# Two early loads of x issued later, and two small VectorE operations put earlier in the last batches of a graph-attention kernel

### Which function is being tuned?

```python
h = jnp.maximum(_layernorm(x, axis=-1), 0.0)
q = split_heads(h @ Wq.T); k = split_heads(h @ Wk.T); v = split_heads(h @ Wv.T)
a = jnp.einsum('bhnd,bhmd->bhnm', q, k) * scale + (adj + adj)[:, None]
row_nonzero = jnp.any(a != 0, axis=-1, keepdims=True)
a = jnp.where(row_nonzero, a, -jnp.inf)
p = jax.nn.softmax(a, axis=-1)          # NaN rows become 0
o = jnp.einsum('bhnm,bhmd->bhnd', p, v).transpose(0, 2, 1, 3).reshape(B, N, D)
x = x + o @ Wo.T
```

### What does the change do?

The load of x for batches 8 and 9, which SyncE issued in its step -2, moves to the end of its step -1. There it stands behind the store of the row statistics of batches 6 and 7 and behind their spread load, which waits until that store has landed. In the step function the x loads move from the first place to the last. The load of x for batches 10 and 11, which ScalarE issued before the exponentials of batch 0, moves behind them, in front of its part of the normalisation of batch 0. In the `finish` of VectorE the reciprocals of the second half of batch 126 (`u`) and the operation that follows them move in front of the bias of the first half of batch 127 (`v`). No operation is added or taken away.

```diff
@@ pairs_loaded
-    first = {-4: 6, -2: 8, 1: 12, 3: 14, 4: 16, 5: 18, 7: 20}
+    first = {-4: 6, -1: 8, 1: 12, 3: 14, 4: 16, 5: 18, 7: 20}
@@ SyncE, step
-                if t.number < 0:
-                    for b in pairs_loaded(t):
-                        load_x(b)
                 ramp = t.number is not None and 0 <= t.number < 12
...
                     for q in pairs_turned(t):
                         if q.within(B):
                             load_spread(q)
+                if t.number < 0:
+
+                    for b in pairs_loaded(t):
+                        load_x(b)
@@ ScalarE, before its steps
             save_v(b0)
 
-            load_x(b0 + 10)
             exponentials(b0, (0, 1))
...
             exponentials(b0, (3,))
             save_qk(b2, 1, bank_b)
 
+            load_x(b0 + 10)
             normalise_last(b0)
@@ VectorE, finish
                 residual(u3)
+                reciprocals(u, 1)
+                live_rows_only(u, 1)
                 bias_inputs(v, 0)
                 biased_max(v, 0)
-                reciprocals(u, 1)
-                live_rows_only(u, 1)
                 biased_max(v, 1)
```

### What does the profiler show before the change?

How to read it: one execution, slowest core, us unless ns; L and a number is a source line. 1 busy time by engine, 2 the same in 40 slices (tenths; PEclk the granted TensorE clock), 3 DMA queues, 4 the chain that set the end, 5 groups by cost and what they waited for, 6 DMA issues and landing times.

```text
span 1737.5 us, 46381 instructions
## 1 busy us (share of the span) xinstructions
PE 1720.8 (99%) x14916; PEld 1412.6 (81%) x14916; DVE 1452.4 (84%) x5774; ACT 1300.6 (75%) x5348; POOL 921.3 (53%) x1028
## 2 busy tenths in 40 slices
PE   9899999999999999999999999999999999999998
PEld 8788888888888888888888888888888888888886
DVE  6899778888888888888888888888888888888877
ACT  5877667777777777777777777777777777777776
POOL 4766545555555555555555555555555555555332
PEclk9999999999999999999999999999999999999999
DMA  7577546566666566566665665666656666656443
GB/s 216 139 188 207 165 138 185 160 177 190 162 177 189 156 184 178 165 181 167 172 190 167 173 188 158 179 177 170 184 161 175 193 165 172 191 149 167 132 137 98
DMA packets 216196, 296.34 MB, mean 171 GB/s; under 512 B 57360, under 2 KB 78096, under 8 KB 215952
## 3 DMA queue, kind: packets, MB, share of 16 engines
q1 hardware_dynamic: 181472, 229.13, 47.2%
q10 hardware_dynamic: 34480, 64.24, 13.2%
HBM read 127.40 MB, written 33.68 MB: 93 GB/s over the span
## 4 chain that ended last, share of the span: by engine, by line
PE 95%; DMA 1%; ACT 1%; SPq 1%; POOL 1%; DVE 0%; issue 0%; ACTq 0%; DVEq 0%; POOLq 0%
PE bank_a L496 13%; PE bank_a L497 13%; PE bank_a L498 13%; PE bank_c L496 8%; PE quad L512 8%; PE bank_o L555 7%; PE bank_c L497 7%; PE bank_b L498 7%; PE bank_b L497 7%; PE bank_b L496 7%; PE bank_c L498 7%; ACT pr L745 1%; DMA spread<-row_stats 1%; DMA xs<-in_x 0%; SPq L424 0%; SPq L419 0%
## 5 line engine op out<-in xcount | busy, mean ns | idle before, releaser
L1205 POOL TENSOR_TENSOR pr<-pr,inv_live 128x512 f32<-128x512 f32 x381 | 452.3, 1201 | 751.7 <-DVE inv_live L1011 751.4
L745 ACT ACTIVATE pr<-a,negmax 128x128 f32<-128x128 f32 x2032 | 789.4, 393 | 2.8 <-DVE negmax L1041 1.6
L1041 DVE CUSTOM_DVE_ANT_0 a<-quad,adj 128x128 f32<-128x128 f32 x2032 | 444.7, 284 | 3.5 <-PE quad L512 3.0
L1024 DVE STREAM_TRANSPOSE blocks<-pr 128x1024 f32<-128x1024 f32 x252 | 313.6, 1244 | 125.2 <-issue 107.9
L745 ACT ACTIVATION_READ_ACCUMULATOR pr<-a,negmax 128x1 f32 x2032 | 388.7, 191 | 0.0
L1050 DVE TENSOR_REDUCE absmax<-a 128x8 f32<-128x1024 f32 x254 | 308.2, 1214 | 0.0
L799 ACT CAST o_hi<-bank_o 128x512 fp32r<-128x512 f32 x126 | 73.8, 586 | 244.1 <-PE bank_o L555 244.1
L496 PE MATMUL bank_c<-w_hi_v,h_hi 128*128 128x512 f32 x512 | 216.9, 424 | 0.1
L497 PE MATMUL bank_c<-w_lo_v,h_hi 128*128 128x512 f32 x512 | 203.9, 398 | 0.0
L498 PE MATMUL bank_c<-w_hi_v,h_lo 128*128 128x512 f32 x512 | 200.3, 391 | 0.0
L496 PE MATMUL bank_a<-w_hi_o,o_hi 128*128 128x512 f32 x500 | 194.9, 390 | 0.4 <-DVE o_lo L987 0.4
(11 more groups left out here) (127 smaller groups left out, 3180.6 us busy)
## 6 DMA issues: line engine op xcount, KB each, us to landing
prT<-blocks SPq DMA_DIRECT2D x2004, 64.0 KB, 2.7
xTs<-in_xT SPq DMA_DIRECT2D x62, 512.0 KB, 4.2
rows<-in_x ACTq DMA_DIRECT2D x124, 256.0 KB, 3.9
out<-rows SPq DMA_DIRECT2D x124, 256.0 KB, 4.7
xs<-in_x ACTq DMA_DIRECT2D x59, 512.0 KB, 4.9
spread<-row_stats SPq DMA_DIRECT2D x62, 256.0 KB, 4.5
adjs<-in_adj SPq DMA_DIRECT2D x64, 128.0 KB, 3.8
xs<-in_x SPq DMA_DIRECT2D x5, 512.0 KB, 7.6
```

What stands on the lines that cost most here:

```text
L745: last = nc.scalar.activation(probs_of(b)[:, i, :], scores_of(b)[:, i, :], ACT.Exp, bias=negmax[:, b.parity, i:i + 1], scale=-1.0, accum_o ...
L1024: nc.vector.transpose(blocks[b.parity][:, :, heads, :].rearrange("p j h q -> p h j q"), pr[:, heads, :].rearrange("p h (j m) -> p h j m", ...
L1041: last = nc.vector.tensor_tensor_reduce(out=scores_of(b)[:, i, :], in0=quad[r][:, c, :], in1=adj2[:, b.parity, :], scale=-SCALE, scalar=3. ...
L1205: nc.gpsimd.tensor_tensor(probs_of(b)[:, heads, :], probs_of(b)[:, heads, :], inv_live[:, b.parity, heads].unsqueeze(2).to_broadcast([P, K ...
```

### How fast was the old version?

| | |
|---|---|
| time, median of 3 runs | 1733.94 us (1733.09 to 1735.51) |
| the profiled execution: its time, its span | 1739.3 us, 1737.5 us |
| TensorE busy (matmuls) | 1720.8 us, 99% of the span |
| VectorE, ScalarE, GpSimd busy | 1452.4, 1300.6, 921.3 us |
| chain that ended last | 95% TensorE, 1% each DMA, ScalarE, GpSimd and SyncE's issuing |
| a load of x by SyncE (512 KB), median from issue to landing | 7.6 us (5 of them) |
| a load of x by ScalarE (512 KB), median | 4.9 us (59 of them) |
| a spread load (256 KB), median | 4.5 us (62 of them) |

### What did the forecast say?

TensorE was taken to bound the kernel; 2.7 us from the start chain plus 1.3 us of slow clock made 4.0 us, with 0 at the end, giving 1730.0 us, range 1726.5 to 1733.3 us.

### Faster or slower?

New time over old: 1.0021, so close to no change.

The changed kernel takes 1738.09 us (median of 11 runs, 1735.90 to 1739.48), the kernel before on the same chip 1733.91 us (11 runs, 1732.69 to 1735.51). The ratio is 1.0021, with a 95% interval of 1.0013 to 1.0029: slower by about 4 us, where 1730.0 us was forecast.

A forecast was written before the change was run, and what follows sets the result against it.

The forecast's parts named there:

- the gap that was to be won: Pipeline fill: TensorE stands 5.0 us for ScalarE's copy of q and k, then half rate costs 2.7 us; 7.7 us available.
- The spread load and VectorE's readiness: Start: first spread load lands near 32 us without the two x loads; VectorE turns first blocks near 37.5, not 41.28 us.
- When x lands: Start: x of batches 8 and 9 lands near 38.5 us, so the chain gains about 2.7 us, not all 5.0.
- The strongest way to the other side: Start: statistics' store still takes 10 us, x lands near 44 us, VectorE stands 3 us longer, time 1737 us; slower: 0.04.
- the even chance: After TensorE's start gap: even chance that the shorter gap leaves the clock up, counted as 1.3 us, half the slow clock's cost.
- The price of 2.7 us: After the start gap: TensorE at half rate for about 5.5 us, 0.43 against 0.23 us a matmul, costs some 2.7 us.
- The end: End: reciprocals come about 1 us earlier, but TensorE waits for batch 125's moved blocks; later bias eats slack; counted 0.

### Why was the prediction wrong?

**The main cause.** The load of x for batches 8 and 9, moved behind the second spread load, lands too late. VectorE's step begins with a wait for it, so its first block transposition starts at 39.84 us, when x has landed (at 39.88 us with both loads and not the end moved, at 39.65 us with this load alone moved). In the two traces of the usual start that leave this load early, it starts at 36.19 and 36.77 us (the profile of before, with its late spread load, has 41.28 us). With this load alone moved the kernel took 1738.81 us against 1735.3 us (ratio 1.0026, 1.0013 to 1.0039); with only the other load moved the ratio was 0.9997, with only the VectorE operations moved 1.0003.

**Why it is late.** At its old place the load was issued at 25.55 us, took 9.1 us and had landed 2.1 us before VectorE began. In the changed kernel SyncE waits for the store of 2 KB of statistics, which took 6.96 us from issue to landing, then issues the second spread load, then x at 35.06 us, which takes 4.70 us. Issued in front of the spread load instead, at 29.89 us, x took 8.59 us, and the kernel was still 1.0012 times as long. So the wait is a part of it, and the later place in SyncE's queue another: the later the load was issued, the less time it took (9.1, 8.59, 4.70 us), but each time it landed later. The Trainium skill, on the page "DMA: Bandwidth & Descriptors" in the section "Issuing engines are not separate DMA queues", says that DMAs started by ScalarE, SyncE or GpSimd run on the same 16 DMA engines and interleave. The spread from 4.70 to 9.1 us for the same load fits that; which neighbouring transfer slowed it was not tried.

**The step that failed: the gap that was to be won.** The prediction took the 5.0 us in which TensorE stands in the profile of before, and 2.7 us of half clock behind it, as the kernel's usual start, and counted 4.0 us of them as gain. But they belong to an execution of 1739.3 us. With the start unchanged and only the VectorE operations moved, TensorE stood 0.82 us and the clock did not fall; that execution took 1733.81 us, and its last scores started 5.6 us earlier (1704.9 against 1710.5). So the median of 1733.94 us, from which the gain was taken off, did not have the gap in it. The hint stood in the table: the profiled execution was 5.4 us over the median and 3.8 us over the slowest of the three timed runs, about the length of the gap.

**The spread load and VectorE's readiness: near in number, not in path.** Without the two x loads beside it, the first spread load was forecast to land near 32 us, and GpSimd's work behind it to let VectorE turn near 37.5 us. In the profile of the changed kernel, where the store in front of it was late, GpSimd began with it at 33.59 us and ended the `pr` that VectorE turns at 38.73 us, so x cost only about 1 us there. With both loads moved and the end as before, GpSimd began at 29.88 us and had `pr` at 34.73 us; VectorE was ready at 37.62 us, because its own operation before took 2.74 us and not 0.85 us (the last section has the rows), and then waited 2.26 us for x.

**When x lands: right in kind, 1.3 us short.** The prediction named the late x as what would limit the gain, at 38.5 us; VectorE could start with it at 39.84 us. Compared with the profiled start (41.28 us) that still looks like a gain; compared with the usual 36.77 us it is a loss of 3.1 us. The strongest way to the other side was therefore wrongly set as well: it asked for x at 44 us, while 39.84 us was enough.

**The clock: the even chance fell on the bad side.** After TensorE had stood 3.43 us its granted clock was 0.66 from 50 to 55 us, and matmuls of 512 columns came 0.43 us apart instead of 0.23 us, which are its levels of 1.2 and 2.4 GHz; after 3.96 us it was 0.50 in the same stretch, and after 2.35 us, in the kernel with x in front of the spread load, 1.00. The Trainium skill's page "TensorE: Matmul & The Clock Gate", Part 1, has these two levels as the states one sees; the spacings here agree. The price of 2.7 us was right for the stretch itself and too high for the whole: with the gap filled by idle products the clock stayed up and the stretch was 2.8 us shorter in the trace, but about 1.3 us were lost again behind it, most of them in TensorE's next wait for ScalarE's copy. The timed runs do not show even the 1.5 us that are left (1738.07 us, 3.6 us over the kernel before, against 3.5 us without the filling).

**The sum as measured.** With both loads moved, against the kernel with only the VectorE operations moved: 3.0 us of later scores of batch 2, 2.7 us of slow clock, 1.2 us back at the next wait, 4.5 us in all by the last scores before 135 us; 4.3 us in the two medians (1739.0 and 1734.7 us).

**The end: right.** The reciprocals, moved forward at the end, were counted as 0, and with them and the operation behind them alone moved the ratio was 1.0003 (0.9994 to 1.0012).

### What carries over to other kernels?

Before a gap in a profile is counted as something to win, compare the profiled execution's own time with the timed runs: where it is longer by about the size of the gap, the gap is likely that execution's and not the kernel's, and a second trace of the same stretch can tell. In an in-order queue, a load that is put behind a wait inherits that wait: ask what the consumer does first, and when the load would have to land for it not to be noticed. A load that looks like competition for another may be the next thing on the path itself.

### What did the runs show of the hardware?

A tiny GpSimd operation can take as long as a VectorE operation that runs beside it. In the profile of before, an addition of 128x1 on GpSimd began 0.11 us after a subtraction on VectorE (VectorE's timeline, then GpSimd's):

```profile
19.77 1.76 DVE L960 TENSOR_TENSOR w_lo_v<-blocks,w_hi_v 128x1536 fp32r<-128x1536 f32 x1
```

```profile
19.88 1.70 POOL L1231 TENSOR_TENSOR varsum<-moments,consts 128x1 f32<-128x1 f32 x1
```

With only the VectorE operations at the end moved, it began 0.35 us ahead of the same subtraction:

```profile
19.49 0.19 POOL L1231 TENSOR_TENSOR varsum<-moments,consts 128x1 f32<-128x1 f32 x1
```

The Trainium skill's "GPSIMD Engine Reference", section 1, says that GpSimd's SBUF interfaces are shared with VectorE, with contention where VectorE has two inputs in SBUF; the subtraction has two, and the rows agree with it. What followed in the profile of before was that the first store of statistics was issued at 22.23 us and not at 20.34 us, and the first spread load at 26.92 us, 0.27 us behind the load of x for batches 10 and 11; with the operations at the end alone moved it was issued at 25.16 us, 1.38 us ahead of that load, and took 6.20 us, not 8.97 us. That this order is what made the gap of 5.0 us is plausible from the two traces, but was not tried. The profile of the changed kernel had the same slow addition (1.79 us) and late store (22.40 us, against 20.2 to 20.6 us in the six other traces), but there both x loads were out of the way, and the first spread load took 6.1 us.

It goes the other way too. With both loads moved, VectorE's subtraction for the low part of h began 0.19 us after a longer one of GpSimd and took 2.74 us, until 0.55 us after that had ended (GpSimd's timeline, then VectorE's); in the profile of the changed kernel the same operation took 0.85 us:

```profile
34.69 2.38 POOL L1251 TENSOR_TENSOR w_lo_o<-prT,w_hi_o 128x1024 fp32r<-128x1024 f32 x1
34.88 2.74 DVE L979 SCALAR_TENSOR_TENSOR h_lo<-xTs,h_hi 128x512 fp32r<-128x512 f32 x1 [1.15 <-ACT h_hi L818]
```
